# Redoing the preparation of a four-layer graph kernel: counts by ones, wide bf16 one-hot squares, and the first eight tiles fetched beside it

## The chip, the cores and the metric
The kernel runs on 1 core of a Trainium2 chip. The metric is device time in microseconds, the median of several runs. A profile is one execution recorded by the hardware profiler; its engines are PE (TensorE: PE for matmuls, PEld for weight loads), DVE (VectorE), ACT (ScalarE), POOL (GpSimd) and SP (SyncE, which issues DMAs).

## The reference
A graph of 10000 nodes with 512 features and 10000 edges (src, dst), sorted by dst, goes through four layers. After each one the result is added to the input and normalized by rows.
```python
# layer 0: message passing with edge features, a two-layer perceptron, batch norm
msg = relu(x[src] + edge_attr); agg = segment_sum(msg, dst, 10000)
h = x + agg;  h = x + (relu(h @ W1 + b1) @ W2 + b2)
h = (h - h.mean(0)) * rsqrt(h.var(0) + eps) * gamma + beta
# layer 1: edges and self-loops, weighted by degrees counted over src
out = relu(segment_sum(dis[row] * dis[col] * (x @ W.T + b)[row], col, n))
# layer 2: segments that begin at src: means over the segment that a node is in
seg = searchsorted(src, arange(n), 'right') - 1        # a search over src, which is not sorted
out = (segment_sum(x, seg) / counts)[seg]              # counts = dst - src + 1
# layer 3: edges and self-loops weighted by degrees counted over dst, two products
out = segment_sum(norm * (x @ W_conv)[row], col) ; out = (out + b_conv) @ W_lin + b_lin
```
So the kernel must count, on the chip, how many edges each node has as source and as target, where each tile of 128 nodes has its run of edges, and which leaf of the search each node ends at.

## The kernel before
Nodes lie in NT = 80 tiles of P = 128. One function, build, holds everything. It is written in phases; each has one instruction list per engine, and a barrier with a clearing of semaphores (end_phase) stands between phases.

The first phase is the **preparation** (lines 103 to 506). SyncE loads eight index arrays (L186). A node number n is split in a high part n >> 7 (its tile) and a low part n & 127 (its partition), for sources, targets and leaves (L270 to L288); the search along a fixed path is done with the arrays pth, pr and pl (L278 to L281). Then a loop runs over the 80 columns of edges (L297 to L309 on VectorE, L203 on GpSimd, L228 on ScalarE, L459 on TensorE). For each column the engines make one-hot rows: VectorE the target's low part (hot) and three f32 ones for the leaves (hot_leaf), GpSimd the source's low part, ScalarE both high parts (far and hot_high). TensorE adds their products into the PSUM tiles psS and psD (degrees by low and high part) and psL (leaf and count by high and low part). Four slots are in use.

After the loop comes a chain (L311 to L449), nearly all on VectorE, in which almost every instruction waits for the one before (step). Tile counts come out of psD by two small matmuls and give each tile's start (startc). GpSimd fetches each tile's run of edges (run_i, L219). VectorE turns it into fields (fld: source, edge and target index for the first 128 edges of the tile, A, and for the next 64, B, written twice over halves of 64). TensorE turns them, and VectorE writes them into IDX, dlA and dlB (L383 to L392). From L394 on come the leaf's scans and the segment keys, to the reciprocal at L449. A flag, mode, chooses another path (TablePass) for unsorted or crowded edges; with these inputs it is 0.

The second phase is the **first layer** (L671 to L1047). It allocates its tiles, loads w1, w2, b1 and the batch-norm columns (L746 to L749), clears gA, gB, mA and mB (L767, L768, L813, L814), and splits the weights in a rounded and a rest part (w1p, w2p; L937 on ScalarE, L831 on VectorE). Its main loop goes through 20 rounds q of four tiles, as a pipeline written out by hand (pipe), each engine with its own order of steps. GpSimd gathers, for a pair of tiles, x rows and edge rows: gA and mA for 128 edges, gB and mB for 64, twelve indirect DMAs a round (gather, L779 to L805). VectorE adds them (addA, addB) and makes one-hot rows; ScalarE rounds them (highA, highB), VectorE takes the rest (lowA, lowB); TensorE sums by node (sums, psA), turns (turn, psT) and multiplies (first, psG, L1017; second, psU, L1027). Stage numbers in the pipe calls are rounds of delay: the messages of round q are made in slot q, summed and turned in slot q + 1 and multiplied in slot q + 2. Two halves of gA and mA (2Q = 8 tiles) let GpSimd run two rounds ahead. The three other layers follow (from L1050), and the change doesn't touch them.

Of the kernel before, what the change touches and what calls it, by code (L numbers as in the profile page):

```python
# [49 lines left out]
def build(nc, x, ea, src_cols, dst_cols, runs, dst_steps, path, path_right, path_left,  # L50
          leaf_dst, leaf_src, dst_rows, w1, b1, w2, bn_cols, wt, b, wc, bc, wl, bl, out):
    ctx = ExitStack()
    with ctx:
# [18 lines left out]
        def rows(t):  # L72

            return bass.ds(t * P, P)
# [28 lines left out]

        ld = [sem(f"prep_load{i}") for i in range(10)]
        p_iota = sem("p_iota")
        p_dve = sem("p_dve")
        p_hot = sem("p_hot")
        p_hot_src = sem("p_hot_src")
        p_src_col = sem("p_src_col")
        p_far = sem("p_far")  # L110
        p_hot_high = sem("p_hot_high")
        p_src_seen = sem("p_src_seen")
        p_hot_used = sem("p_hot_used")
        p_run = sem("p_run")

        ev = {name: sem(name) for name in (
            "parts_in",
            "degrees_summed", "node_counts", "tile_counts", "tile_counts_in", "starts", "blocks_in", "flags_in",
            "flags_summed", "fields_in", "fields_turned", "lasts_in", "lasts_turned", "carries_in",
            "carries_turned", "rids_in", "last_rids_in", "last_rids_turned", "key_rows_in", "keys_turned",  # L120
            "columns_in", "columns_turned")}
        p_sqrt = sem("p_sqrt")
        with ExitStack() as s:
            iota_h = sb(s, "iota_h", [P, P], BF16)
            zeros_h = sb(s, "zeros_h", [P, D], BF16)
            sc = sb(s, "sc", [P, NT], I32)
# [5 lines left out]
            pm = sb(s, "pm", [P, NT, LEVELS])  # L132
# [5 lines left out]
            nodec_i = sb(s, "nodec_i", [P, NT], I32)  # L138
            node = sb(s, "node", [NT, P])
            nodec = sb(s, "nodec", [P, NT])  # L140
            tri = sb(s, "tri", [NT, NT])
            part_i = sb(s, "part_i", [P, 6, NT], I32)
            part = sb(s, "part", [P, 6, NT])
# [4 lines left out]
            leaf = sb(s, "leaf", [P, NT])  # L148
            count = sb(s, "count", [P, NT])
            SLOTS = 4  # L150
            src_col = sb(s, "src_col", [P, 2, SLOTS])
            hot_high = sb(s, "hot_high", [P, SLOTS, 2, NT], BF16)
            far = sb(s, "far", [P, SLOTS, 2, NT])
            hot = sb(s, "hot", [P, SLOTS, 2, P], BF16)
            hot_leaf = sb(s, "hot_leaf", [P, SLOTS, 3, P])
            deg = sb(s, "deg", [P, 2, NT])
            cntc = sb(s, "cntc", [NT, 1])
# [24 lines left out]

            with nc.Block() as block:
                @block.sync
                def _(sp):
                    for i, (to, of) in enumerate(((sc, src_cols), (dc, dst_cols), (steps, dst_steps), (pth, path),  # L186
                                                  (pr, path_right), (pl, path_left), (ldst, leaf_dst),
                                                  (lsrc, leaf_src))):
                        sp.dma_start(to[:], of).then_inc(ld[i], 16)

                    sp.wait_ge(ev["rids_in"], 1)
                    sp.dma_start(rid_dram, sg[:, 2, :]).then_inc(ld[8], 16)
                    sp.wait_ge(ld[8], 16)

                @block.gpsimd
                def _(pool):
# [3 lines left out]
                    nc.gpsimd.iota(nodec_i[:], [[P, NT]], base=0, channel_multiplier=1).then_inc(p_iota, 1)  # L200

                    pool.wait_ge(ev["parts_in"], 1)
                    with pool.Fori(0, NT // (2 * SLOTS)) as k:  # L203
                        for h in (0, 1):
                            c = k * 2 * SLOTS + h * SLOTS
                            nc.gpsimd.tensor_copy(src_col[:, h, :], part[:, 1, bass.ds(c, SLOTS)]
                                                  ).then_inc(p_src_col, 1)
                            pool.wait_ge(p_src_col, k * 2 + h + 1)
                            for u in range(SLOTS):
                                pool.wait_ge(p_hot_used, c + u + 1)  # L210
                                pool.nop().then_inc(p_src_seen, 1)
                                nc.gpsimd.tensor_scalar(hot[:, u, 0, :], iota_h[:], src_col[:, h, u:u + 1], None,
                                                        ALU.is_equal).then_inc(p_hot_src, 1)

# [7 lines left out]

                @block.scalar
                def _(act):

                    act.wait_ge(ev["parts_in"], 1)
                    act_steps = 16
                    with act.Fori(0, NT // act_steps) as k:  # L228
                        for j in range(act_steps):
                            c, u = k * act_steps + j, j % SLOTS  # L230
                            for i in range(2):
                                nc.scalar.activation(far[:, u, i, :], iota[:, 0:NT], ACT.Square, scale=-1.0,
                                                     bias=part[:, 2 * i, bass.ds(c, 1)]).then_inc(p_far, 1)
                            act.wait_ge(p_hot_used, c + 1)
                            act.wait_ge(p_far, c * 2 + 2)
                            nc.scalar.activation(hot_high[:, u, :, :], far[:, u, :, :], ACT.Relu, scale=-1.0,
                                                 bias=ones[:, 0:1]).then_inc(p_hot_high, 1)
# [5 lines left out]
                def _(dve):  # L243
# [9 lines left out]
                    V.memset(ones[:], 1.0)  # L253
                    V.memset(zeros_h[:], 0.0)
# [4 lines left out]
                    V.memset(hot[:], 0.0)  # L259
                    dve.wait_ge(p_iota, 4)  # L260
                    V.tensor_copy(iota[:], iota_i[:])
                    V.tensor_copy(iota_h[:], iota_i[:])
                    V.tensor_copy(pcol[:], pcol_i[:])
                    V.tensor_copy(node[:], node_i[:])
                    step(V.tensor_copy(nodec[:], nodec_i[:]))
                    V.tensor_scalar(ident[:], iota[:], pcol[:], None, ALU.is_equal)
                    V.tensor_scalar(tri[:], iota[0:NT, 0:NT], pcol[0:NT], None, ALU.is_gt)
                    V.tensor_scalar(leaf[:], nodec[:], 1.0, None, ALU.add)

                    for i, c in enumerate((sc, dc)):  # L270
                        dve.wait_ge(ld[i], 16)
                        V.tensor_scalar(part_i[:, 2 * i, :], c[:], 7, None, ALU.arith_shift_right)
                        V.tensor_scalar(part_i[:, 2 * i + 1, :], c[:], P - 1, None, ALU.bitwise_and)


                    for i in (3, 4, 5):
                        dve.wait_ge(ld[i], 16)
                    step(V.tensor_tensor(pm[:], pth[:], pr[:], ALU.mult))  # L278
                    step(V.tensor_reduce(low[:], pm[:], AX.X, ALU.max))
                    step(V.tensor_tensor(pm[:], pth[:], pl[:], ALU.add))  # L280
                    step(V.tensor_reduce(upp[:], pm[:], AX.X, ALU.min))  # L281

                    step(V.tensor_tensor(tmp[:], low[:], upp[:], ALU.is_ge))
                    step(V.scalar_tensor_tensor(out=low[:], in0=tmp[:], scalar=float(FAR), in1=low[:],
                                                op0=ALU.mult, op1=ALU.add))
                    step(V.tensor_copy(low_i[:], low[:]))
                    V.tensor_scalar(part_i[:, 4, :], low_i[:], 7, None, ALU.arith_shift_right)
# [1680 lines left out]
```

## Time and profile before
| | us |
|---|---|
| median of 3 runs | 1735.4 (1733.65 to 1737.02) |
| the profiled execution's own time | 1736.31 |
| its span, first to last instruction | 1734.5 |
| mean granted clock of TensorE, share of full | 0.942 |

| stage | from, to (us) | what goes on |
|---|---|---|
| loads and splitting | 0 to 17 | eight loads, the search path, high and low parts |
| one-hot loop | 17 to 102 | 80 columns on four engines |
| chain | 102 to 138.5 | starts, runs, fields, leaf scans, keys |
| first layer, filling | 139 to 195 | clears, weights, gathers, rounds 0 and 1 |
| first layer, steady, and the rest | from 195 | 20 rounds of products, then three layers |

A profile row of the timeline reads: start, duration, engine, line, operation, tile written <- tiles read, shapes, and in brackets how long the engine had been idle and what released it. A SPq or POOLq row is a DMA being issued.

### The profile page before, as it was taken

To read this page: it belongs to the slowest core of one execution; us is meant where nothing else is said; L and a number is where in the kernel's file an instruction comes from. 1 tells how busy PE (TensorE), PEld (TensorE's weight loads), DVE (VectorE), ACT (ScalarE), POOL (GpSimd) and SP (SyncE) were. 2 spreads that over 40 slices of the span, in tenths; PEclk is the share of its full clock that TensorE was granted. 3 is DMA by queue.
4 is the path that set the end of the run, shared out by engine and by line. 5 is a ranking of instruction groups with operands and counts; after the bars stand their busy time and mean duration, and the time that the engine had idled before them with its cause. 6 is when DMAs were issued, how large, how long until landed. Compare 5 with 4: busy or idle time off the path is not lost. (4 is left out here: it accounts for less than half of the span.)

```text
span 1734.5 us, 33025 instructions
## 1 busy us (share of the span) xinstructions
PE 1521.7 (88%) x6713; PEld 1072.8 (62%) x6713; DVE 1427.7 (82%) x3128; ACT 948.3 (55%) x1894; POOL 923.7 (53%) x1076
## 2 busy tenths in 40 slices
PE   4731699999999999948999997899997999969996
PEld 1310588888888888736887785334333777756553
DVE  7875688888888888549999995799996888848887
ACT  5931345455454545415666665688883333337776
POOL 4625775444455550015655552766532777767773
PEclk9965799999999999968999999999998999989998
DMA  1004474545545452235776673666641111114665
GB/s 45 0 4 150 118 207 139 166 140 150 148 144 164 142 153 60 61 115 182 229 225 214 220 233 123 205 193 190 193 146 39 50 49 49 50 54 147 190 192 173
DMA packets 152322, 236.42 MB, mean 136 GB/s; under 512 B 30371, under 2 KB 61715, under 8 KB 152272
## 3 DMA queue, kind: packets, MB, share of 16 engines
q1 hardware_dynamic: 119568, 169.01, 30.9%
q0 software_dynamic: 32704, 66.86, 13.5%
q8 instruction: 16, 0.26, 0.1%
q14 instruction: 34, 0.28, 0.1%
HBM read 203.18 MB, written 68.20 MB: 156 GB/s over the span
## 5 line engine op out<-in xcount | busy, mean ns | idle before, releaser
L1027 PE MATMUL psU<-w2p,gT 128*128 128x512 f32 x960 | 239.6, 402 | 2.2 <-DVE gT L876 2.2
L1017 PE MATMUL psG<-hT,w1p 128*128 128x512 f32 x960 | 235.1, 398 | 5.4 <-DVE hT L871 5.4
L1306 PE MATMUL n_psU<-wt_parts,n_xT 128*128 128x512 f32 x960 | 235.2, 394 | 0.0
L1017 PEld LDWEIGHTS psG<-hT,w1p 128*128 128x128 f32 x960 | 181.9, 190 | 49.2 <-issue 5.8
L1306 PEld LDWEIGHTS n_psU<-wt_parts,n_xT 128*128 128x128 f32 x960 | 181.8, 189 | 38.1
L1027 PEld LDWEIGHTS psU<-w2p,gT 128*128 128x128 f32 x960 | 177.1, 189 | 41.3 <-DVE gT L876 2.7
L774 POOL DMA_INDIRECT gA<-in_x,slotidx x80 | 92.4, 1155 | 173.7 <-issue 162.8
L1182 POOL TENSOR_TENSOR X<-X,aB 128x512 f32 (+1 forms) x80 | 110.7, 1387 | 138.2 <-DMA X<-d_dram 137.3
L972 ACT ACTIVATE sq<-ds,real 128x512 f32<-128x512 f32 x80 | 58.0, 725 | 125.3 <-DVE ds L884 125.3
L1382 POOL DMA_INDIRECT n_gA<-table,n_idx x80 | 87.0, 1087 | 57.8 <-issue 57.0
L1657 ACT ACTIVATE n_xT<-n_psT 128x512 f32<-128x512 f32 x80 | 47.8, 597 | 115.7 <-PE n_psT L1682 115.7
L1532 PE MATMUL n_psA<-n_gA,n_ohA 128*128 128x512 f32 x160 | 86.8, 625 | 18.9 <-DMA n_gB<-table,n_idx 16.4
L1611 POOL TENSOR_TENSOR X<-n_xn,cl 128x512 f32 (+1 forms) x80 | 102.3, 1279 | 0.4 <-DVE n_xn L1104 0.4
L774 POOL DMA_INDIRECT mA<-in_ea,slotidx x80 | 82.1, 1026 | 24.4 <-issue 24.1
L944 ACT ACTIVATE pA<-mA 128x512 fp32r<-128x512 f32 x80 | 50.3, 629 | 77.7 <-DVE mA L838 77.7
L1773 POOL DMA_INDIRECT n_gA<-table,n_idx x80 | 80.3, 1004 | 22.5 <-issue 17.7
L1219 DVE TENSOR_TENSOR n_x<-n_x,cB 128x512 f32<-128x512 f32 x80 | 84.9, 1061 | 7.8 <-DMA n_x<-in_x 7.8
L1904 PE MATMUL n_psO<-wls,n_aT 128*128 128x512 f32 x160 | 90.5, 650 | 0.0
L1280 ACT ACTIVATE n_h<-n_psU,dis 128x512 f32<-128x512 f32 x80 | 54.9, 686 | 63.3 <-PE n_psU L1306 58.5
L866 DVE TENSOR_TENSOR hs<-psA,xs 128x512 f32<-128x512 f32 x80 | 55.0, 689 | 38.4 <-PE psA L997 18.8
L1264 ACT ACTIVATE n_xn<-X,n_nb,n_rs 128x512 f32 (+1 forms) x80 | 65.1, 814 | 38.6 <-DVE n_nb L1243 38.5
L1540 PE MATMUL n_psF<-X,cB 128*128 (+1 forms) x160 | 82.9, 607 | 3.0 <-ACT X L1504 3.0
(332 smaller groups left out, 3994.9 us busy)
## 6 DMA issues: line engine op xcount, KB each, us to landing
xs<-in_x SPq DMA_DIRECT2D x80, 256.0 KB, 3.8
d_dram<-ds SPq DMA_DIRECT2D x80, 256.0 KB, 3.1
X<-d_dram SPq DMA_DIRECT2D x80, 256.0 KB, 3.6
n_x<-in_x SPq DMA_DIRECT2D x80, 256.0 KB, 3.0
table<-n_h SPq DMA_DIRECT2D x80, 256.0 KB, 3.1
n_y<-table SPq DMA_DIRECT2D x80, 256.0 KB
out_x<-n_xo SPq DMA_DIRECT2D x80, 256.0 KB
n_rid<-rid_dram SPq DMA_DIRECT2D x80, 64.0 KB, 2.9
```

The costliest lines, as they stand in the source:

```text
L774: pool.indirect_dma_start(out=into, out_offset=None, in_=table, in_offset=bass.IndirectOffsetOnAxis(ap=slotidx[:, v, field:field + 1], axi ...
L1017: last_one = mm(psG[m % 2][:, :], w1p[:, i, c, f], hT[:, j, c, :], start=c + i + j == 0, stop=c + i == DC)
L1027: last_one = mm(psU[u % 2][:, :], gT[:, i, c, f], w2p[:, j, c, :], start=c + i + j == 0, stop=c + i == DC)
L1182: nc.gpsimd.tensor_tensor(state(t), state(t), aB[:], ALU.mult).then_inc(da_in, 1)
L1219: V.tensor_tensor(xl[:, u % 2, :], xl[:, u % 2, :], cB[:], ALU.add).then_inc(xc_in, 1)
L1306: last_one = mm(psU[u % 2][:, :], xT[:, u % 2, i, f], wp[:, j, c, :], start=False, stop=c + i == DC)
L1382: pool.indirect_dma_start(out=into, out_offset=None, in_=table, in_offset=bass.IndirectOffsetOnAxis(ap=slotidx[:, c, k, field:field + 1], ...
L1532: mm(psA[u % 4][:, :], ohA[:, u % Q, :], gA[:, u, :], start=True, stop=False)
L1540: mm(psF[:, :], kh[:, u % 2, :], state(t), start=first_one, stop=last_one).then_inc(F_done, 1)
L1611: nc.gpsimd.tensor_tensor(state(t), xn[:, u % 2, :], cl[:], ALU.add).then_inc(X_in, 1)
L1773: pool.indirect_dma_start(out=into, out_offset=None, in_=table, in_offset=bass.IndirectOffsetOnAxis(ap=slotidx[:, c, k, field:field + 1], ...
L1904: mm(psO[u % 4][:, :], aT[:, u % Q, :], ws[:], start=True, stop=True).then_inc(O_done, 1)
```

## The change
- The loop over 80 columns is replaced by wide squares: a tile [128, values, 16] in bf16 holds, for 16 columns of edges at once, a one-hot row over 80 or 128 values, the column being the innermost index. VectorE makes one by comparing iota_w (each value 16 times, written once by ScalarE) with 16 parts spread over the values. TensorE takes one column of it as an operand by a step of 16 elements.
- The targets' high squares (dst_hi, five chunks) are made first and kept. TensorE multiplies each of their 80 columns by a matrix of ones: the counts by tile, on all partitions (psX). A mask and a sum along the row (below) give startc; the two small matmuls are gone.
- The chain from the runs to IDX follows at once. VectorE does the path's sums while the runs are fetched. The B fields are computed once and copied.
- The degrees and leaves come after the indices: low squares (lo, two buffers) are the stationary side, high squares the moving one. The leaves take one matmul of 4 x 80 columns for each column of edges: leaf_hi times four weights, in leaf_w (one buffer), one of them by ScalarE.
- The leaf sums then have nodes on partitions; an addition and two transposes give the old layout.
- The first layer's weights, inputs and messages are allocated ahead of the preparation. SyncE loads w1, w2, b1, the batch-norm columns and eight tiles of x there; ScalarE clears gA, mA, gB and mB and rounds the weights; VectorE subtracts; GpSimd issues the 24 gathers of rounds 0 and 1 as soon as IDX is written.
- The first layer leaves out what was done. For mode 1 it restores what the table pass needs.
```diff
-                    with pool.Fori(0, NT // (2 * SLOTS)) as k:
...
+                    for i, (to, of) in enumerate(((dc, dst_cols), (sc, src_cols), (steps, dst_steps), (pth, path),
...
+                    sp.dma_start(ds[:], w1.rearrange("(c p) n -> p c n", p=P)).then_inc(w_ld[0], 16)
...
+                    for t in range(2 * Q):
+                        sp.dma_start(xs[:, t, :], x[rows(t), :]).then_inc(xs_ld[t], 16)
...
+                    pool.wait_ge(clear, 4)
+                    pool.wait_ge(ev["index_A"], 1)
+                    for k in range(Q):
+                        for u in (0, 1):
+                            fetch(gA[:, 2 * k + u, :], x, k, SRC_A + u, gA_ld[2 * k + u])
+                        for u in (0, 1):
+                            fetch(mA[:, 2 * k + u, :], ea, k, EID_A + u, mA_ld[2 * k + u])
+                        if k == 0:
+                            pool.wait_ge(ev["index_B"], 1)
+                        fetch(gB[:, k, :], x, k, SRC_B, gB_ld[k])
+                        fetch(mB[:, k, :], ea, k, EID_B, mB_ld[k])
...
+                    for to in (gA, mA, gB, mB):
...
+                    for k in range(NCH):
+                        act.wait_ge(leaf_hi_in, k + 1)
+                        if k >= 1:
+                            act.wait_ge(lo_used, 2 * NCH + k)
+                        nc.scalar.activation(leaf_w[:, 0, :, :], leaf_hi[:, k % 2, :, :], ACT.Copy,
+                                             scale=pcol1[:, 0:1]).then_inc(leaf_0_in, 1)
...
+                    for k in range(NCH):
+                        V.tensor_tensor(dst_hi[:, k, :, :], iota_w[:, 0:NT, :], over_values(part_h[:, 2, chunk(k)], NT),
+                                        ALU.is_equal).then_inc(dst_hi_in, 1)
...
+                    step(V.tensor_tensor(below[:], tri[:], psX[0:NT, 0:NT], ALU.mult))
+                    step(V.tensor_reduce(startc[:], below[:], AX.X, ALU.add))
...
+                    def low_hots(i, field, k):
+                        if i >= 2:
+                            dve.wait_ge(lo_used, i - 1)
+                        V.tensor_tensor(lo[:, i % 2, :, :], iota_w[:], over_values(part_h[:, field, chunk(k)], P),
+                                        ALU.is_equal).then_inc(lo_in, 1)
...
+                    for k in range(NCH):
+                        low_hots(k, 3, k)
+                    for k in range(NCH):
+                        low_hots(NCH + k, 1, k)
+                        if k >= 2:
+                            dve.wait_ge(lo_used, NCH + k - 1)
+                        V.tensor_tensor(src_hi[:, k % 2, :, :], iota_w[:, 0:NT, :],
+                                        over_values(part_h[:, 0, chunk(k)], NT), ALU.is_equal).then_inc(src_hi_in, 1)
+                    for k in range(NCH):
...
+                        V.tensor_tensor(leaf_hi[:, k % 2, :, :], iota_w[:, 0:NT, :],
+                                        over_values(part_h[:, 4, chunk(k)], NT), ALU.is_equal).then_inc(leaf_hi_in, 1)
+                        low_hots(2 * NCH + k, 5, k)
+                        dve.wait_ge(leaf_hi_in, k + 1)
+                        if k >= 1:
+                            dve.wait_ge(lo_used, 2 * NCH + k)
+                        for f in range(3):
+                            V.tensor_tensor(leaf_w[:, (2, 1, 3)[f], :, :], leaf_hi[:, k % 2, :, :],
+                                            over_values(weight[:, f, chunk(k)], NT), ALU.mult).then_inc(leaf_1_in, 1)
+                    for i, (w, of) in enumerate(((w1p, ds), (w2p, hs))):
+                        dve.wait_ge(w_hi, i + 1)
+                        V.tensor_tensor(w[:, 1, :, :], of[:], w[:, 0, :, :], ALU.subtract)
...
+                            mm(psX[:, 0:NT], ones_h[:], dst_hi[:, k, :, j], start=False, stop=False)
...
+                            last_one = mm(psD[:, 0:NT], lo[:, k % 2, :, j], dst_hi[:, k, :, j], start=False, stop=False)
...
+                            last_one = mm(psS[:, 0:NT], lo[:, i % 2, :, j], src_hi[:, k % 2, :, j],
+                                          start=False, stop=False)
...
+                            last_one = mm(psL[:, 0:4 * NT], lo[:, i % 2, :, j],
+                                          leaf_w[:, :, :, j].rearrange("p f v -> p (f v)"), start=False, stop=False)
```

## Rows read from the trace of the kernel before
**Rows 1.** The page: its line of busy times, and one group of costliest instructions.
```profile
PE 1521.7 (88%) x6713; PEld 1072.8 (62%) x6713; DVE 1427.7 (82%) x3128; ACT 948.3 (55%) x1894; POOL 923.7 (53%) x1076
...
L774 POOL DMA_INDIRECT gA<-in_x,slotidx x80 | 92.4, 1155 | 173.7 <-issue 162.8
```
**Rows 2.** Windows: length, busy us by engine PE, PEld, DVE, ACT, POOL; clock; DMA.
```profile
17.00:102.00 85.00, 61.25 (x323) 27.07 (x323) 74.47 (x320) 82.26 (x246) 54.59 (x100) 0.92 0.00 0
102.00:139.00 37.00, 6.25 (x34) 4.49 (x33) 24.25 (x97) 0.62 (x2) 1.14 (x1) 0.53 0.02 6
...
158.30:195.10 36.80, 11.26 (x32) 7.75 (x33) 23.08 (x44) 9.50 (x16) 27.37 (x27) 0.55 0.41 110
195.10:225.00 29.90, 29.89 (x128) 24.30 (x129) 20.86 (x38) 12.42 (x21) 21.90 (x23) 0.92 0.50 138
```
**Rows 3.** Timeline of all engines, start of the first layer.
```profile
142.13 3.47 DVE L813 MEMSET mA<- 128x4096 f32 x1 [3.60 <-issue]
...
145.34 1.91 ACT L937 ACTIVATE w1p<-ds 128x2048 fp32r<-128x2048 f32 x1 [42.40 <-DMA ds<-in_w]
...
149.56 2.67 POOL L774 DMA_INDIRECT gA<-in_x,slotidx  x1 [0.96 <-POOL slotidx L789]
...
152.53 1.83 POOL L774 DMA_INDIRECT gA<-in_x,slotidx  x1 [0.30 <-issue]
...
195.11 5.09 PE L1017 MATMUL psG<-hT,w1p 128*128 128x512 f32 x12 [5.43 <-DVE hT L871]
```
**Rows 4.** Timeline, the chain behind the loop.
```profile
103.66 0.15 DVE L319 COPY startc<-psY 80x1 f32<-80x1 f32 x1 [0.40 <-PE psY L476]
...
104.67 1.14 POOL L219 DMA_INDIRECT run_i<-in_runs,start_i  x1 [5.82 <-DVE start_i L322]
...
108.03 0.36 DVE L334 CAST run<-run_i 80x386 f32<-80x386 int32 x1 [1.86 <-DMA run_i<-in_runs,start_i]
...
117.22 0.22 DVE L372 TENSOR_TENSOR fld<-run,vld 80x64 f32<-80x64 f32 x1
...
119.93 0.52 DVE L385 CAST IDX<-psY 128x80 int32<-128x80 f32 x2 [1.21 <-PE psZ L483]
...
122.26 0.42 DVE L394 COPY sg<-psL 80x256 f32<-80x256 f32 x1
...
137.87 0.66 DVE L449 RECIPROCAL rcnt<-psX 128x80 f32<-128x80 f32 x1
```
**Rows 5.** Timeline, VectorE operations with two sources and with one.
```profile
9.15 1.33 DVE L278 TENSOR_TENSOR pm<-pth,pr 128x1120 f32<-128x1120 int32 x1 [5.07 <-DMA pl<-in_path_left]
...
15.13 0.20 DVE L286 CAST low_i<-low 128x80 int32<-128x80 f32 x1
...
16.10 0.41 DVE L294 CAST part<-part_i 128x480 f32<-128x480 int32 x1
...
149.00 2.29 DVE L831 TENSOR_TENSOR w1p<-ds,w1p 128x2048 fp32r<-128x2048 f32 x1
...
151.21 2.29 DVE L831 TENSOR_TENSOR w2p<-hs,w2p 128x2048 fp32r<-128x2048 f32 x1
```
**Rows 6.** Timeline, TensorE: matmuls of 80 columns early and late in the loop, transposes.
```profile
20.29 0.27 PE L464 MATMUL psS<-hot_high,hot 128*128 128x80 bf16 x1
...
20.36 0.27 PE L465 MATMUL psD<-hot_high,hot 128*128 128x80 bf16 x1
...
98.24 0.20 PE L464 MATMUL psS<-hot_high,hot 128*128 128x80 bf16 x1 [0.26 <-ACT hot_high L236]
...
98.27 0.20 PE L465 MATMUL psD<-hot_high,hot 128*128 128x80 bf16 x1
...
180.82 1.89 PE L1006 MATMUL psT<-ident,hs 128*128 128x128 f32 x8
```
**Rows 7.** Timeline, the first iota, and a table load of ScalarE.
```profile
0.87 0.23 POOL L197 IOTA iota_i<- 128x128 int32 x1 [0.41 <-POOLq L1960]
...
16.77 1.28 ACT L232 ACT_TABLE_LOAD   x1 [16.77 <-DVEq L295]
```

More of the change, by code:

```diff
@@ L199, in _ @@
                     nc.gpsimd.iota(node_i[:], [[1, P]], base=0, channel_multiplier=P).then_inc(p_iota, 1)
-                    nc.gpsimd.iota(nodec_i[:], [[P, NT]], base=0, channel_multiplier=1).then_inc(p_iota, 1)
-                    pool.wait_ge(ev["parts_in"], 1)
-                    with pool.Fori(0, NT // (2 * SLOTS)) as k:
[L204 to L213, printed above, removed]
+                    nc.gpsimd.iota(column_i[:], [[P, NT]], base=0, channel_multiplier=0).then_inc(p_iota, 1)
                     pool.wait_ge(ev["blocks_in"], 1)
@@ L223, in _ @@
                 @block.scalar
                 def _(act):
[L226 to L237, printed above, removed]
+                    act.wait_ge(p_iota, 1)
@@ L276, in _ @@
[L276 to L285, printed above, removed]
@@ new lines, in _, with parts @@
+                    for t in range(N // P, NT):
+                        V.tensor_scalar(real[:, t:t + 1], pcol[:], float(N - t * P), None, ALU.is_lt)
+                    def parts(of, i):
+                        V.tensor_scalar(part_i[:, i, :], of[:], 7, None, ALU.arith_shift_right)
+                        step(V.tensor_scalar(part_i[:, i + 1, :], of[:], P - 1, None, ALU.bitwise_and))
+                        step(V.tensor_copy(part_h[:, i:i + 2, :], part_i[:, i:i + 2, :]))
+                    dve.wait_ge(ld[0], 16)
@@ new lines, in _ @@
+                    parts(dc, 2)
+                    dve.wait_ge(wide_in, 1)
+                    for k in range(NCH):
+                        V.tensor_tensor(dst_hi[:, k, :, :], iota_w[:, 0:NT, :], over_values(part_h[:, 2, chunk(k)], NT),
+                                        ALU.is_equal).then_inc(dst_hi_in, 1)
+                    dve.wait_ge(ld[1], 16)
+                    parts(sc, 0)
+                    dve.wait_ge(ld[2], 16)
+                    step(V.tensor_tensor(dcmp[:], steps[:, 0:NT], steps[:, 1:NT + 1], ALU.is_gt))
@@ L316, in _ @@
+                    step(V.tensor_reduce(flags[:, 0:1], dcmp[:], AX.X, ALU.max))
+                    for i in (3, 4):
+                        dve.wait_ge(ld[i], 16)
+                    step(V.tensor_tensor(pr[:], pth[:], pr[:], ALU.mult))
                     dve.wait_ge(ev["tile_counts"], 1)
-                    V.tensor_copy(cntc[:], psX[0:NT, 0:1]).then_inc(ev["tile_counts_in"], 1)
-                    dve.wait_ge(ev["starts"], 1)
-                    step(V.tensor_copy(startc[:], psY[0:NT, 0:1]))
+                    step(V.tensor_tensor(below[:], tri[:], psX[0:NT, 0:NT], ALU.mult))
@@ new lines, in _ @@
+                    step(V.tensor_tensor(tmp[:], low[:], upp[:], ALU.is_ge))
+                    step(V.scalar_tensor_tensor(out=low[:], in0=tmp[:], scalar=float(FAR), in1=low[:],
+                                                op0=ALU.mult, op1=ALU.add))
+                    step(V.tensor_copy(low_i[:], low[:]))
+                    parts(low_i, 4)
+                    for i in (6, 7):
+                        dve.wait_ge(ld[i], 16)
+                    step(V.tensor_tensor(tmp[:], ldst[:], lsrc[:], ALU.subtract))
@@ L477, in _, with targets @@
+                    def targets(k):
+                        pe.wait_ge(lo_in, k + 1)
+                        for j in range(CH):
+                            last_one = mm(psD[:, 0:NT], lo[:, k % 2, :, j], dst_hi[:, k, :, j], start=False, stop=False)
+                        last_one.then_inc(lo_used, 1)
                     pe.wait_ge(ev["flags_in"], 1)
```

358 lines of the change are left out of this document (201 added, 157 removed).

## The prediction
> **What bounds the kernel now.** I read the page's busy times first: TensorE is busy for 88% of the span [rows 1], so most of the kernel is bound by matmuls which the change leaves alone. Then the windows by stage [rows 2]. In the steady first layer TensorE is busy for 29.89 of 29.90 us at a granted clock of 0.92. The stretches ahead of it are another thing. The reader is to see three of them there. The one-hot loop takes 85 us and no other stage runs beside it. Then 37 us in which TensorE is busy for 6.25 us at half clock: a chain of small VectorE steps, each behind the one before. Then the first layer's filling up to the first matmul into psG at 195.11 [rows 3], in whose last 36.8 us VectorE is busy for 23.08 us and TensorE for 11.26 us, while GpSimd issues gathers. Everything up to 195.11 is serial: what the change takes off there comes off the end, as the rounds after it keep TensorE full and are not changed. So I need only one number, the new time of that first psG matmul. The old preparation ends at 138.53 (137.87 plus 0.66, [rows 4]), so the first layer needs 56.6 us from there.
>
> **Prices.** A VectorE operation with two 4-byte sources takes 2.29 us for 2048 columns and 1.33 us for 1120 [rows 5]: 1.03 ns a column, two values of 4 bytes read each. One such source takes 0.41 us for 480 columns and 0.20 for 80 [rows 5]: 0.52 ns a column, one value of 4 bytes. Both are 7.7 bytes read per ns. The new wide squares have two bf16 sources, 4 bytes a column; no row shows such an operation. The bounds are 0.52 and 1.03 ns a column. I take 0.52, since the byte rate is what the two rows share. Of two in a row the second starts 0.08 us before the first ends (149.00 plus 2.29, and 151.21, [rows 5]), and some 0.15 us of each is not by column. That makes 0.74 us for 80x16 = 1280 columns (1.40 at the full price) and 1.14 us for 2048 (2.21). The Trainium skill (VectorE: DVE Perf Modes, the perf-mode tier table) has 1224 ns for a bf16 tensor_tensor of 2048 columns; by it the sum would be the same.
>
> On TensorE two bf16 matmuls of 80 columns, each with its own weight load, start 0.07 us apart early in the loop and 0.03 apart later [rows 6]: 0.83 ns a column, which is 1.2 GHz, and 0.42, which is 2.4 GHz. All these read contiguous columns. The new ones read every 16th value, both as moving and as stationary side, and no row shows that. The far row is the f32 transposes, eight in 1.89 us, 0.236 each, 1.84 ns a column at half clock [rows 6]. I take contiguous prices and keep p, the ns per column, as the open quantity.
>
> **The change, step by step.** Times are from the span's start.
> 1. ScalarE spreads the iota: first iota written at 1.1, a table load of 1.28 [rows 7], a copy of 2048 columns at 1.91 [rows 3]: 4.4. The new memsets and casts on VectorE end before that.
> 2. Five high squares of the targets, 5 x 0.74 = 3.7: 8.1. Source parts 0.65, sortedness flags 0.55, the path product 1.36 [rows 5]: 10.7. TensorE's 80 counting matmuls follow by chunks of 16 and end 1.1 us after the last square, at 9.2: nothing.
> 3. Mask and reduction 0.55, then three small steps and the issue as now (103.66 to 104.67, [rows 4]), 1.5 together: 12.2. The gather of runs takes 3.4 us (104.67 to 108.03), beside which VectorE does the three path operations it had done before (4.0 us, three times the 1.33 of [rows 5]). In flight with it are now 4 MB of weights and inputs which SyncE issues ahead: 0 to 3 us, I take 1.5. Runs in use at 17.5. Of the old loop, 85 us, nothing is left ahead of this.
> 4. Run to fields is 10.7 us now (108.03 to 118.72). The second half's six steps (117.22 to 118.72, 1.5 us) become one copy of 0.3: 9.5, to 27.0. Three transposes 0.7 and two casts 0.55: source and edge indices at 28.3, the B indices at 29.3.
> 5. GpSimd now issues 24 gathers from 28.3. It stands ahead of nothing in its queue. Apart, one costs 1.155 on average [rows 1] plus 0.30 to the next: 35 us. Beside a two-source VectorE operation two took 2.67 and 1.83 [rows 3]; at 2.97 for every one they end at 28.3 + 71.3 = 99.6, just under the end found below. I cost it at nothing: the cover is 0.3 us if each takes as long as the worst row, and 36 us by the mean.
> 6. Keys 1.1, the leaf's integer parts and weights 2.9 (fifteen small steps of 0.2 to 0.25): 33.3.
> 7. Target degrees: five chunks; VectorE 1.14 each, TensorE 16 x 0.07 = 1.1 plus the hand-over: 1.3 each, 6.5: 39.8. Source degrees: 1.14 + 0.74 each on VectorE, 9.4: 49.2.
> 8. Leaves. The weighted square has one buffer: VectorE waits with its three products (2.2 us) until TensorE has read the chunk before. TensorE's 16 matmuls of 320 columns take 2.1 us at 2.4 GHz and 4.3 at 1.2. TensorE will stand still for 2.2 us in each round, so I take the mean, 3.2. The next high and low squares (1.88) hide in it. So 4.1 + 4 x (2.2 + 0.3 + 3.2) = 26.9: 76.1. ScalarE's part (1280 columns, about 1.3) fits beside the products.
> 9. The two subtractions for the weights' low halves, moved here, 2 x 2.21 = 4.4, cover TensorE's last chunk (3.2): 80.5. Degrees, leaf sums and their two transposes 1.8: 82.3. The tail from the copy of sg to the last reciprocal is unchanged, 122.26 to 138.53 [rows 4], 16.3: 98.6. Two reciprocals of 0.66 moved to the end, 1.3: 99.9.
> 10. First layer: 3.6 us to its first VectorE operation [rows 3] stay; the memsets of 3.5 and 1.8 us and the subtractions are gone, one of 0.5 is left: 104.0. Eight tiles lie ready, so GpSimd no longer sets the pace of rounds 0 and 1, and VectorE does. Their VectorE work is 23.1 us; the old stretch took 36.8 [rows 2]. By order of issue I find 11.2 for round 0 (a low part waits 0.8 us for ScalarE's high part, and there is little else to do) and 15.3 for round 1: 26.5, so psG starts at 130.5. GpSimd meanwhile fetches round 2 in about 19 us and is not late for it. Round 2 starts at half clock as it did, 0.92 on average.
>
> The step from 195.1 to 130.5 is 64.6 us. Against its own time the profiled run (span 1734.5, time 1736.3) would come to 1671.7; the median of the runs shown is 0.9 lower: 1735.4 - 64.6 = **1670.8 us**. Of the gain 38.6 us is preparation and 26.0 the filling.
>
> **Rivals.**
> (a) VectorE pays the full price for the wide squares. For: every two-source row does. Dearer by 3.3 in step 2, 4.6 and 8.7 in step 7; a leaf round becomes 3 x 1.40 + 3.61 = 7.8, 12.2 more. Together 28.8: 1699.6.
> (b) TensorE sets the pace, since it reads with a stride. With p ns a column: counting 6.4p instead of 5.5, targets 6.4p instead of 6.5, sources 6.4p instead of 9.4, four leaf waits 20.5p instead of 12.8, the last chunk 5.1p instead of 4.4. The sum is 44.8p - 38.6. At p = 0.83 it is nothing; at 1.67 (four times the fast row, near the f32 transposes' 1.84) it is 36.2 more: 1707.0. The Trainium skill (SBUF — State Buffer, the note on cachelines in the section on Door 1) says that accesses which each fall in a new line of 16 bytes pay a penalty, as all of these do at 32 bytes apart.
> (c) Slower than before: the same place, but beyond the point at which the gain is eaten, 44.8p - 38.6 = 64.6, p = 2.30, or 0.18 us for a matmul of 80 columns. At four times the half-clock row, p = 3.3, it is 109 more: 1780. Against it: even 4-byte transposes do 1.84.
> (d) VectorE and GpSimd hold one another up. For: the gather of 2.67 us ended 0.9 us after a VectorE operation did [rows 3, 5]. If each of 24 gathers also held VectorE for its 1.0 us, that is 24 more: 1694.8. Against: the second subtraction took 2.29 like the first with a gather beside it [rows 5]. If instead the gathers alone were held for two operations each, some 5 us apiece, the preparation would end at 148 and not 99.9: 1719. The Trainium skill (SBUF — State Buffer, SBUF: two separate sides) has the pair of ports as an exclusive lock against which a two-source operation counts; the two long gathers agree.
>
> **How the numbers follow.** Forecast 0.60; (a) 0.10; (b) up to p = 1.7, 0.16; (d) 0.08; between, so that little changes, 0.02; (c) 0.04. The forecast's own range: 1661 if leaves run at full clock (4.4 less), the transfers do not crowd (1.5), targets go at VectorE's pace (0.8) and the filling has no wait (3.4); and some 14 us above, if TensorE stays at half clock (4.4) and the filling keeps ten of its old 36.8: 1660 to 1685. To leave out no more than 2 in 10 it must take in (a), (d) and (b) up to 1.67: **1660 to 1707**. A measurement of this kernel can tell about 0.2%, 3.5 us. Faster 0.93, same 0.02, slower 0.05, the last being (c) and 0.01 for what I don't see.
>
> **What would show it.** A wide square of 1280 columns at 0.8 us (right) or 1.5 (rival a). Counting matmuls 0.035 to 0.07 apart (right), 0.13 or more (b). The gather of runs at about 12 and its data in use at 17.5. The first of 24 gathers at 28.3, the last before the end, spaced 1.3 to 3.0. Leaf rounds 5.7 us apart. Last VectorE operation of the preparation at 99.9, first matmul into psG at 130.5, and after it the same distances as before. It is wrong if sixteen strided matmuls outlast their squares, if the end waits for GpSimd, or if the later layers take another time with other addresses and another start.

## The result and the profile after
The kernel with the change takes 1711.6 us (median of 4 runs, 1708.1 to 1715.6) against 1736.2 for the kernel before in the same session (1733.7 to 1738.6): a ratio of 0.9861, with an interval of 0.9840 to 0.9881. It is faster, by 24.6 us or 1.4%. The forecast was 1670.8 with a range up to 1707.0, so it missed, and on the side of rival (b).

The profiled execution took 1712.7 us, its span 1710.9. First the page's line of busy times, then windows of the same stages as [rows 2] (length, busy us by engine PE, PEld, DVE, ACT, POOL with instruction counts; clock; DMA share; GB/s): counting, degrees, leaves, the tail, the filling and the first full round. The clock column's 1.00 up to 142.5 is not to be taken at its word; the last section says why.
```profile
PE 1545.7 (90%) x6713; PEld 1088.6 (64%) x6713; DVE 1390.3 (81%) x2853; ACT 887.7 (52%) x1660; POOL 864.6 (51%) x970
```
```profile
2.00:17.00 15.00, 12.61 (x85) 10.49 (x85) 7.82 (x26) 14.99 (x8) 0.00 (x0) 1.00 0.97 330
32.00:69.00 37.00, 28.85 (x174) 25.16 (x173) 26.95 (x46) 1.37 (x1) 28.16 (x24) 1.00 0.39 113
69.00:124.00 55.00, 44.30 (x76) 10.55 (x74) 20.01 (x24) 7.07 (x6) 0.74 (x1) 1.00 0.01 2
124.00:142.50 18.50, 4.62 (x23) 2.93 (x23) 11.76 (x43) 0.00 (x0) 0.00 (x0) 1.00 0.01 4
142.50:170.50 28.00, 10.48 (x32) 7.54 (x32) 22.64 (x45) 9.72 (x16) 15.05 (x17) 0.93 0.25 73
170.60:201.20 30.60, 30.60 (x128) 24.77 (x129) 21.07 (x38) 12.37 (x20) 19.78 (x21) 0.90 0.49 137
```
TensorE did as many instructions as before (6713) and was busy for 24 us longer. In the leaves' 55 us it is busy for 44.3 us with 76 matmuls and VectorE for 20.0. The timeline says what that busy time is (start, duration, engine, line, operation, tiles, shapes, count, and the idle time ahead with what ended it):
```profile
4.07 3.77 DVE L336 TENSOR_TENSOR dst_hi<-iota_w,part_h 128x1280 bf16<-128x1280 bf16 x5 [0.22 <-ACT iota_w L275]
4.96 11.89 PE L558 MATMUL psX<-dst_hi,ones_h 128*128 128x80 bf16 x80 [1.95 <-DVE dst_hi L336]
17.02 0.23 DVE L349 TENSOR_TENSOR below<-tri,psX 80x80 f32<-80x80 f32 x1 [6.78 <-PE psX L551]
18.37 1.06 POOL L251 DMA_INDIRECT run_i<-in_runs,start_i  x1 [16.85 <-DVE start_i L353]
22.05 0.36 DVE L368 CAST run<-run_i 80x386 f32<-80x386 int32 x1
33.83 1.02 POOL L256 DMA_INDIRECT gA<-in_x,IDX  x1 [14.40 <-DVEq L420]
38.37 2.36 DVE L360 TENSOR_TENSOR lo<-iota_w,part_h 128x2048 bf16<-128x2048 bf16 x2
39.65 12.45 PE L564 MATMUL psD<-dst_hi,lo 128*128 128x80 bf16 x80 [6.95 <-DVE lo L360]
51.92 12.42 PE L583 MATMUL psS<-src_hi,lo 128*128 128x80 bf16 x80
64.16 0.25 PE L551 MATMUL psD<-zeros_h 128*128 128x80 bf16 x1
68.74 0.99 POOL L256 DMA_INDIRECT mB<-in_ea,IDX  x1 [0.30 <-issue]
77.69 9.47 PE L594 MATMUL psL<-leaf_w,lo 128*128 128x320 bf16 x16 [2.55 <-DVE leaf_w L471]
87.27 2.30 DVE L471 TENSOR_TENSOR leaf_w<-dst_hi,weight 128x1280 bf16<-128x1280 bf16 x3 [7.85 <-PE psL L594]
89.71 9.47 PE L594 MATMUL psL<-leaf_w,lo 128*128 128x320 bf16 x16 [2.55 <-DVE leaf_w L471]
124.95 0.42 DVE L486 COPY sg<-psY 80x256 f32<-80x256 f32 x1 [0.74 <-PE psY L600]
141.83 0.59 DVE L544 RECIPROCAL dis<-deg 128x80 f32<-128x80 f32 x1
145.53 0.63 DVE L940 TENSOR_TENSOR mA<-mA,gA 128x512 f32<-128x512 f32 x1
170.59 5.49 PE L1114 MATMUL psG<-hT,w1p 128*128 128x512 f32 x12 [4.46 <-DVE hT L973]
```
A counting matmul of 80 columns takes 11.89 / 80 = 0.149 us, where those in the old loop started 0.03 to 0.07 apart [rows 6]. One of 320 columns takes 9.47 / 16 = 0.592. Both are 1.85 ns a column. VectorE's idle time names TensorE: 6.78 us before the mask, 7.85 before each of the last four rounds of products. The squares themselves cost what was forecast: 3.77 us for five.

The preparation ends at 142.42 (141.83 plus 0.59), where it had ended at 138.53: it became 3.9 us longer. The first layer's filling went from 56.6 us to 28.2. Together that is 24.5 us less, by which the first psG matmul moved, from 195.11 to 170.59. The profiled time outside this stretch is 1542.1, against 1541.2 before: but for 0.9 us the change of time lies ahead of psG, as forecast.

### The profile page after: what moved, and what is told of

It is laid out like the page before. It is cut to its first block and busy times, and to the rows that moved or that the text cites. A ratio compares the mean times of both kernels' runs of the same rounds, so it can differ in the third digit from the quotient of the medians.

```text
span 1710.9 us, 31176 instructions
## 1 busy us (share of the span) xinstructions
PE 1545.7 (90%) x6713; PEld 1088.6 (64%) x6713; DVE 1390.3 (81%) x2853; ACT 887.7 (52%) x1660; POOL 864.6 (51%) x970
## 5 line engine op out<-in xcount | busy, mean ns | idle before, releaser
L1404 PEld LDWEIGHTS n_psU<-wt_parts,n_xT 128*128 128x128 f32 x960 | 181.9, 190 | 38.4
L881 POOL DMA_INDIRECT gA<-in_x,slotidx x72 | 82.7, 1149 | 186.9 <-DVE pA L955 172.2
L968 DVE TENSOR_TENSOR hs<-psA,xs 128x512 f32<-128x512 f32 x80 | 55.0, 688 | 39.8 <-PE psA L1096 19.7
L881 POOL DMA_INDIRECT mA<-in_ea,slotidx x72 | 73.6, 1022 | 21.9 <-issue 21.9
```

Source lines behind the costliest of these rows:

```text
L881: pool.indirect_dma_start(out=into, out_offset=None, in_=table, in_offset=bass.IndirectOffsetOnAxis(ap=slotidx[:, v, field:field + 1], axi ...
L1404: last_one = mm(psU[u % 2][:, :], xT[:, u % 2, i, f], wp[:, j, c, :], start=False, stop=c + i == DC)
```

## The experiments
**Columns in groups of 4.** The innermost index of every square is 4 columns and not 16, so a matmul's operands step by 8 bytes and not by 32. The wide operations stay as large. All kernels below that name a step differ in CV (high squares, the moving side) and CL (low squares, the stationary side).
```diff
-            dst_hi = sb(s, "dst_hi", [P, NCH, NT, CH], BF16)
-            lo = sb(s, "lo", [P, 2, P, CH], BF16)
+            dst_hi = sb(s, "dst_hi", [P, NCH, CH // CV, NT, CV], BF16)
+            lo = sb(s, "lo", [P, 2, CH // CL, P, CL], BF16)
...
-                            last_one = mm(psD[:, 0:NT], lo[:, k % 2, :, j], dst_hi[:, k, :, j], start=False, stop=False)
+                            last_one = mm(psD[:, 0:NT], lo[:, k % 2, j // CL, :, j % CL], dst_hi[:, k, j // CV, :, j % CV], start=False, stop=False)
```


> All wide squares with groups of 4 columns innermost in place of 16, so TensorE reads both sides 8 bytes apart and not 32; VectorE's operations keep their size. Theory A (a moving column that lies alone in its line of memory costs 1.85 ns): matmuls of 80 columns go from 0.152 to 0.067 us, of 320 from 0.59 to 0.27 at half clock; counting ends 5.6 us earlier, targets 6, sources 3, each leaf round 12.0 to 6.9, the last chunk 5.2: some 40 us, about 1671 us. Theory B (weight loads with a step cost it) says the same here. Theory C (any step costs it): 1711. Wide squares stay at 0.82 and 1.23 us.

Measured: 1678.1 us (1676.5 to 1679.0), ratio to before 0.9667 (0.9651 to 0.9684). From its timeline:
```profile
4.77 6.06 PE L565 MATMUL psX<-dst_hi,ones_h 128*128 128x80 bf16 x80 [1.76 <-DVE dst_hi L343]
36.21 6.81 PE L571 MATMUL psD<-dst_hi,lo 128*128 128x80 bf16 x80 [6.95 <-DVE lo L367]
69.80 4.74 PE L601 MATMUL psL<-leaf_w,lo 128*128 128x320 bf16 x16 [2.55 <-DVE leaf_w L478]
```
The same matmuls take half as long (0.93 ns a column of the leaves), and the first psG matmul comes at 136.14, 34.5 us sooner. That is what the step of 32 bytes costs above one of 8. Little else changed: ScalarE's iota_w is smaller in this layout, so the squares start 0.2 us sooner. Theory A had 1671, some 7 us less. Part of that is the leaf matmul, 0.296 us where it had 0.27; another 2.6 us went at the runs, issued 6.0 us sooner (12.32) but in use only 3.4 sooner (18.62).

**Groups of 8** (16 bytes apart), one run.
```diff
-            CL, CV = 4, 4
+            CL, CV = 8, 8
```


> Groups of 8 columns, 16 bytes apart. Theory A: still one column in each 16-byte piece, so 0.152 us for 80 columns and 0.59 for 320, about 1711. If the price grows gradually with the step: between, some 0.11 us and about 1690.

Measured: 1713.2 us. The price is back:
```profile
4.78 11.63 PE L565 MATMUL psX<-dst_hi,ones_h 128*128 128x80 bf16 x80 [1.76 <-DVE dst_hi L343]
76.73 9.29 PE L601 MATMUL psL<-leaf_w,lo 128*128 128x320 bf16 x16 [2.55 <-DVE leaf_w L478]
```
1.81 ns a column at 16 bytes, 1.85 at 32. From 8 to 16 bytes it doubles; beyond that it hardly rises.

**Only the moving side in groups of 4**, the stationary side still 32 bytes apart; one run.
```diff
-            CL, CV = 4, 4
+            CL, CV = 16, 4
```


> Only the high squares (the moving side) in groups of 4; the low squares (weights) keep a step of 16. Theory A: like step4, about 1671 us (0.9 us more for a second iota of ScalarE ahead of the first square). Theory B: 0.15 us for 80 columns where the weights have the step (targets, sources, leaves), 0.07 for the counting matmuls, whose weights are contiguous: about 1706.

Measured: 1675.7 us.
```profile
71.52 4.80 PE L603 MATMUL psL<-leaf_w,lo 128*128 128x320 bf16 x16 [2.55 <-DVE leaf_w L480]
```
Sixteen leaf matmuls take 4.80 us against 4.74 with both sides close together. Sixteen of the sources' 80 columns take 1.44 against 1.37. So the stationary side's step costs next to nothing while its load runs beside a matmul; the price is that of the moving side. The theory that the weight loads are dear falls.

**The moving side contiguous.** VectorE then writes each square with the values innermost, and its second source stands still along them; one run.
```diff
-            CL, CV = 4, 4
+            CL, CV = 16, 1
```


> High squares with the value innermost: moving side contiguous, weights at a step of 16. Theory A: matmuls of 80 columns 0.067 us, of 320 0.27. VectorE then spreads one part over values with a step of 0: at the full price 1.40 us for 1280 columns in place of 0.82, leaf rounds 8.8 us, about 1686; at the half price about 1671. Theory B: matmuls as in the changed kernel and 14 us more from VectorE, 1725.

Measured: 1692.6 us, some 7 above what I expected. Groups of 4 had come out 7 above its own expectation, from which this one was reckoned. Between the two kernels psG moves by 14.7 us (136.14 to 150.84), where 15 was expected.
```profile
4.23 7.10 DVE L345 TENSOR_TENSOR dst_hi<-iota_v,part_h 128x1280 bf16<-128x1280 bf16 x5 [0.38 <-ACT iota_v L284]
5.78 1.25 PE L567 MATMUL psX<-dst_hi,ones_h 128*128 128x80 bf16 x16 [2.77 <-DVE dst_hi L345]
45.08 1.49 DVE L465 TENSOR_TENSOR src_hi<-iota_v,part_h 128x1280 bf16<-128x1280 bf16 x1
```
TensorE now keeps up with the squares, but the squares cost 1.42 to 1.49 us and not 0.82: the full price that rival (a) had named, here for a source that doesn't move. So a contiguous layout is no cure: it hands the bound to VectorE. The layout has to serve both, which is why groups of a few columns are the thing to look at.

**Two buffers for the weighted square**, at 32 bytes (one run) and at 8 (four runs). The second buffer lies over the path arrays, which are dead by then.
```diff
+            with ExitStack() as over:
+                pth = sb(over, "pth", [P, NT, LEVELS], I32)
...
+            leaf_w1 = sb(s, "leaf_w1", [P, CH // 4, 4, NT, 4], BF16)
...
-                        if k >= 1:
-                            dve.wait_ge(lo_used, 2 * NCH + k)
+                        if k >= 2:
+                            dve.wait_ge(lo_used, 2 * NCH + k - 1)
```


> The changed kernel (step of 16) with the second buffer. Rounds of 12.0 become TensorE's 9.5: 4 x 2.5 = 10 us less, 1702. If the forecast had missed by the buffer's wait and not by the step, the round would fall to 6 or 7 and the time to about 1690.

> step4 with a second buffer for the leaves' weighted squares (over the path arrays, which are done with), so VectorE's three products need not wait for TensorE. If that wait is the rest of a leaf round (7.28 us in step4: 4.74 matmuls, 2.55 idle of TensorE), a round becomes TensorE's 4.75 and four rounds give 10 us: 1668. If something else holds the round, 1678.

Measured: 1698.4 at 32 bytes. At 8 bytes 1668.3 (1663.4 to 1670.2), ratio 0.9605 (0.9581 to 0.9630). One row of each, in that order:
```profile
65.66 46.64 PE L604 MATMUL psL<-leaf_w,lo 128*128 128x320 bf16 x80 [1.19 <-DVE leaf_w L481]
```
```profile
55.76 23.07 PE L604 MATMUL psL<-leaf_w,lo 128*128 128x320 bf16 x80 [2.57 <-DVE leaf_w L481]
```
All 80 leaf matmuls run without a gap. What that wins is the wait: psG starts at 159.67 and not at 170.59, 10.9 us sooner, about four gaps of 2.55. At 8 bytes it is 125.85 against 136.14, 10.3. The single buffer is a cost of its own, foreseen in step 8, and not the main one.

**Is it the clock?** Sixteen matmuls of 512 contiguous columns are added ahead of the degrees, into a PSUM tile that nobody reads, at 32 and at 8 bytes (the latter with two buffers); one run each.
```diff
+                    for _ in range(16):
+                        mm(psW[:, :], ones_h[:], iota_w[:].rearrange("p v c -> p (v c)")[:, 0:D], start=True, stop=True)
```


> The changed kernel with 16 extra contiguous matmuls of 512 columns (6.8 us at half clock) into a spare PSUM tile, in TensorE's idle time ahead of the targets, to raise the granted clock before the matmuls with a step. Theory memory (the line's price is in ns): 0.152 us for 80 columns also at 2.4 GHz, about 1712. Theory clock (2.2 cycles a column): 0.076 while the clock is up, 6 us less or more, 1690 to 1706.

> step4_two_buffers with the 16 extra contiguous matmuls ahead of the targets. If at a step of 8 bytes the price is the array's own, the leaves' chunks fall from 4.6 to 2.3 us while the clock stays up, VectorE's 4.1 sets the round: 3 to 5 us less, 1664. If the clock falls again as with a step of 32 bytes, or the price is the memory's, 1668.

Measured: 1713.2 and 1666.1 us, both without gain: the first psG matmul is at 170.62 (170.59 without them) and at 125.91 (125.85). At 32 bytes, three windows (columns as above), the first within the added matmuls and two behind them, then two rows of the timeline:
```profile
36.00:38.00 2.00, 2.00 (x9) 0.74 (x7) 1.79 (x9) 0.00 (x0) 1.39 (x3) 1.00 0.63 200
39.80:43.40 3.60, 3.60 (x25) 3.47 (x25) 1.99 (x2) 0.00 (x0) 2.69 (x4) 1.00 0.16 44
44.00:47.60 3.60, 3.60 (x25) 3.48 (x24) 1.59 (x2) 0.00 (x0) 2.69 (x4) 0.50 0.62 197
```
```profile
32.91 5.41 PE L585 MATMUL psW<-iota_w,ones_h 128*128 128x512 bf16 x15 [0.22 <-issue]
39.65 12.44 PE L572 MATMUL psD<-dst_hi,lo 128*128 128x80 bf16 x80 [1.33 <-DVE lo L368]
```
In the first window nine matmuls of 512 contiguous columns take 2 us, 0.43 ns a column, so the clock was up. Of the strided matmuls TensorE then has 25 in 3.6 us at a granted clock of 1.00, and 25 in 3.6 us at 0.50. Their price doesn't follow the clock. At 8 bytes it doesn't either. Of the leaf matmuls it has 8 in 2 us at 0.50 and at 1.00 (windows of the kernel with two buffers and nothing added), and with the added matmuls the rows are as long as without:
```profile
56.00:58.00 2.00, 2.00 (x8) 0.88 (x7) 2.00 (x3) 1.36 (x1) 1.70 (x2) 0.50 0.28 100
60.00:62.00 2.00, 2.00 (x8) 0.81 (x7) 1.89 (x3) 1.36 (x1) 1.56 (x2) 1.00 0.52 131
```
```profile
36.83 6.79 PE L575 MATMUL psD<-dst_hi,lo 128*128 128x80 bf16 x80 [2.44 <-DVE lo L371]
55.84 23.08 PE L607 MATMUL psL<-leaf_w,lo 128*128 128x320 bf16 x80 [2.56 <-DVE leaf_w L482]
```
6.79 and 23.08 us; without the added matmuls it was 6.78 and 23.07.

**Groups of 2** (4 bytes apart), two buffers; one run.
```diff
-            CL, CV = 4, 4
+            CL, CV = 2, 2
```


> step4_two_buffers with groups of 2 columns: 4 bytes apart on TensorE, four columns in each 16-byte piece. If only one column or more in a piece counts, matmuls stay at 0.076 us for 80 columns and 0.29 for 320, 1668. If the price still falls with the step, 0.067 and 0.27, 2 us less. VectorE's squares, in runs of two elements, stay at 0.82 and 1.23 if pairs are all that counts; at 1.49 and 2.29 otherwise, 1690.

Measured: 1661.3 us.
```profile
59.64 1.22 DVE L370 TENSOR_TENSOR lo<-iota_w,part_h 128x2048 bf16<-128x2048 bf16 x1
63.21 2.40 PE L604 MATMUL psL<-leaf_w,lo 128*128 128x320 bf16 x16 [0.94 <-DVE leaf_w L481]
67.28 2.44 PE L604 MATMUL psL<-leaf_w,lo 128*128 128x320 bf16 x16 [1.68 <-DVE leaf_w L481]
```
Sixteen leaf matmuls take 2.40 us, 0.47 ns a column, near the 0.42 of the contiguous ones at 2.4 GHz [rows 6]; the granted clock is 1.00 from 62 to 76 us. It is this that I had not expected: I had 0.27 us for each, and they took 0.15. At a granted clock of 0.50 they gain little: sixteen of 80 columns take 1.22 us (44 to 52 us), against 1.37 at 8 bytes. So a step of 4 bytes follows the clock, and a step of 8 costs about what a contiguous column costs at half clock. The leaf rounds start 4.07 us apart, and the idle time ahead of them names VectorE. TensorE is out of it, while VectorE still pays only 1.22 us for 2048 columns. The first psG matmul is at 122.99.

**The first eight tiles' gathers put back** to the start of the first layer; the early loads, clears and weights stay. 32 bytes, one buffer, five runs.
```diff
-                    for k in range(Q):
-                        for u in (0, 1):
-                            fetch(gA[:, 2 * k + u, :], x, k, SRC_A + u, gA_ld[2 * k + u])
...
+                    for k in range(Q):
+                        for u in (0, 1):
+                            early(gA[:, 2 * k + u, :], x, k, SRC_A + u, gA_ld[2 * k + u])
```


> The changed kernel with the 24 gathers of rounds 0 and 1 issued at the start of the first layer and not beside the preparation; loads, clears and weights stay early. If the fetching ahead is what made the filling shorter (28 us for 57), GpSimd's 24 gathers at 1.3 us set its pace again: first psG matmul some 46 us after the first gather as before, 19 us later than in the changed kernel, 1731. If the early loads and clears did it: 1712.

Measured: 1727.9 us (1726.7 to 1730.8), ratio 0.9953 (0.9932 to 0.9974).
```profile
141.59 0.59 DVE L539 RECIPROCAL dis<-deg 128x80 f32<-128x80 f32 x1
177.00 1.02 POOL L873 DMA_INDIRECT mB<-in_ea,IDX  x1 [0.30 <-issue]
184.50 0.79 PE L1121 MATMUL psG<-hT,w1p 128*128 128x512 f32 x1 [5.32 <-DVE hT L980]
```
Without gathers beside it the preparation ends at 142.18 and not at 142.42. So 24 gathers beside VectorE's work cost the preparation 0.24 us, and rival (d) is out. VectorE waited for TensorE in much of that stretch, which could have hidden a cost; but its squares of 2048 columns take 1.22 to 1.23 us with and without gathers beside them, and still 1.22 in groups of 2, where VectorE hardly waits and the gathers run beside it. The filling takes 42.3 us, against 28.2 with early gathers and 56.6 before: the gathers are worth 14.1 us, and 14.3 of the gain are in the filling without them, where the loads, clears and weights were moved too (which of these it was stays open). I had expected psG 19 us later; it came 13.9 later, at 184.50, 40.5 us after the first gather and not 46.

**The 4 MB of loads behind the runs.** SyncE issues the weights and inputs only when the runs' gather has landed; 8 bytes, two buffers, one run.
```diff
+                    sp.wait_ge(p_run, 16)
                     sp.dma_start(ds[:], w1.rearrange("(c p) n -> p c n", p=P)).then_inc(w_ld[0], 16)
```


> step4_two_buffers with SyncE's loads of weights and inputs held until the gather of runs has landed. There the gather took 6.3 us from issue to use, 3.4 in the kernel before. If the 4 MB beside it are the cause, it is back to 3.4 to 4.1 (VectorE's three path operations) and the first index comes 2.1 us earlier: 1666. If not, 1668 or, should weights or inputs come late, more.

Measured: 1664.0 us. The runs in use with the loads ahead, then behind:
```profile
12.32 1.06 POOL L261 DMA_INDIRECT run_i<-in_runs,start_i  x1 [10.80 <-DVE start_i L363]
19.08 0.36 DVE L378 CAST run<-run_i 80x386 f32<-80x386 int32 x1 [3.10 <-DMA run_i<-in_runs,start_i]
```
```profile
12.32 1.06 POOL L262 DMA_INDIRECT run_i<-in_runs,start_i  x1 [10.81 <-DVE start_i L364]
16.02 0.36 DVE L379 CAST run<-run_i 80x386 f32<-80x386 int32 x1
```
Issued at the same moment, the runs are used 3.1 us sooner, and VectorE no longer waits for them. The first psG matmul is at 122.88 and not at 125.85. Read the gain there: the whole times (1664.0, and a median of 1668.3 whose profiled run took 1663.4) are too far spread to show 3 us.

**All of it together**: 4 bytes, two buffers, loads behind the runs; five runs.

> Columns in groups of 2 (innermost step 4 bytes), two buffers for the weighted square, and SyncE issues the 4 MB of weights and inputs only once the runs have landed; nothing else. My theory (VectorE's squares set the pace where the step is 4 bytes; the loads crowd the runs' gather): squares stay at 0.82 and 1.22 us, counting ends as with step 4 bytes and two buffers, the gather of runs is issued at 11.5, and its data are in use at about 15.1 instead of 18.91, as with loads behind runs at 8 bytes (12.32 to 16.02); leaf rounds 4.1 us apart; first psG matmul some 3.5 us ahead of 122.99, at 119.5; time 1661.3 - 3.5 = about 1658. A rival: with less work left ahead of the end, the weights and inputs that now start later come too late for the first layer, so that psG is held by a DMA or by ScalarE's rounding and stays at 123: about 1661. If the jump to full clock in the leaf rounds was a thing of one run, the leaf rounds are at 4.6 us and the time is 1662 or above.

Measured: 1658.5 us (1657.9 to 1660.8), ratio to before 0.9555 (0.9541 to 0.9569), the best of all, 53 us under the kernel with the change as it was.
```profile
15.14 0.36 DVE L379 CAST run<-run_i 80x386 f32<-80x386 int32 x1
67.69 2.40 PE L605 MATMUL psL<-leaf_w,lo 128*128 128x320 bf16 x16 [1.63 <-DVE leaf_w L482]
119.33 5.49 PE L1125 MATMUL psG<-hT,w1p 128*128 128x512 f32 x12 [4.46 <-DVE hT L984]
```
The runs are in use at 15.14, the leaf rounds are 4.1 us apart with 2.40 us of matmuls as before, so the full clock in them was no matter of one run, and psG starts at 119.33. From 170.59 that is 51.3 us: 34.5 by the step of 8 bytes, 10.3 by the second buffer, 2.9 by the step of 4, 3.7 by the loads.

## Why the prediction was wrong
It missed in one quantity, **p, the price of a strided column on TensorE**, which steps 2, 7 and 8 took at the contiguous value. In step 2 "TensorE's 80 counting matmuls follow by chunks of 16 and end 1.1 us after the last square": they took 0.149 us each, not 0.07, and end 9 us after it. Rival (b) is what happened. The measured 1.85 put into its own formula gives 44.8 x 1.85 - 38.6 = 44.3 us more, 1715.1, and 1711.6 was measured; of the 3.5 between, 2.4 are the filling. The runs settle the cause: with the step at 8 bytes 34.5 us come back; added matmuls that raise the clock bring none; the stationary side's step costs nothing worth naming.

Two choices made it a miss. I gave contiguous prices the largest chance though no row had a stride, and what the Trainium skill says under rival (b) (SBUF — State Buffer, the note on cachelines in the section on Door 1), a penalty for each access in a new line of 16 bytes, spoke against them. And I ended the range at p = 1.67, "four times the fast row", when the same sentence named the f32 transposes' 1.84 [rows 6] as the far row. With that as the end the range would have reached 1714.6 and held the time. The range also left out the 1719 that rival (d) names for gathers held for two operations each, though it claims to take (d) in; held by that, it would have been right for a wrong reason.

Point by point, forecast against measured:
- **Up to the indices** (steps 1 to 4): the B indices at 29.3, measured 34.0. The iota and the squares are as forecast; TensorE's counting (p) makes the runs be issued at 18.37, not 12.2. From issue to use they took 3.7 us here, and VectorE took them up without a wait: the loads were issued at the start, and at 18 us the crowding of step 3 (1.5 us by my estimate) did not show. In the kernels that issue sooner it is 6.8 us against 3.7, so it is 3.1 when it shows.
- **The gathers** (step 5): nothing, right. They run from 33.83 to 69.73, 1.5 us apart on average, and end 73 us ahead of the preparation's end. 0.24 us is what they cost the preparation. The two long ones of [rows 3] were no measure for 24.
- **Degrees** (step 7): forecast 15.9 us; from the first low square at 38.4 to TensorE's last matmul at 64.1 it is 25.7. The targets' and the sources' 160 matmuls follow one another without a gap, 0.15 us each. VectorE's squares, forecast at 1.14, took 1.23.
- **Leaves and what covers them** (steps 8 and 9): forecast 31.3 us, measured 59.1 (64.1 to 123.2). Five chunks of 9.47 and four gaps of 2.55. The gap was forecast (2.2 plus 0.3); the chunk was put at 3.2. The rounds are 12.0 us apart, not 5.7. This is the largest term: 27.8 of the 42.5 us by which the preparation overran.
- **The tail** (step 9): 82.3 to 99.9 forecast, 17.6 us; 124.95 to 142.42, 17.5. Right.
- **The filling** (step 10): 30.6 us forecast, 28.2 measured, the one gain that came in full and 2.4 better.
- **Rival (a)**: false for this layout. A square of 1280 columns takes 0.75 us in a row of five, 0.82 alone. The Trainium skill (VectorE: DVE Perf Modes, the perf-mode tier table) has 1224 ns for 2048 bf16 columns with two sources; the trace agrees with 1.22 to 1.23. With one source standing still along the innermost index the price was 1.42 in a row of five and 1.48 to 1.49 alone.

The net of it: 42.5 us lost in the preparation and 2.4 won in the filling are 40.1; 170.6 is that far above the forecast 130.5. So a preparation that was to be 38.6 us shorter came out 3.9 longer, and the change won only by what it moved beside it.

## What to carry to other kernels
A layout that makes one engine's work wide gives the next engine a step: price both. Here a few columns innermost (2 or 4) kept VectorE's half price. TensorE got the contiguous price back with 2, within 0.05 ns, and paid twice that with 4 and four times with 16; with 1 it was VectorE that paid nearly twice as much. And where the forecast rests on a price that no row shows, let the range go out to the farthest row that you name for it.

## What was not expected of the hardware
- The moving side of a bf16 matmul cost, per column, 0.42 or 0.83 ns contiguous by clock [rows 6], 0.47 at 4 bytes apart with the clock at 1.00, 0.90 at 8 (23.07 us for 80 x 320), 1.81 at 16 and 1.85 at 32. At 8 and 16 bytes that is 1.80 and 1.81 ns for each 16 bytes passed over (at 4 bytes 1.88, where it hardly exceeds the contiguous column), and 32 bytes cost little more than 16. The Trainium skill (SBUF — State Buffer, the note on cachelines in the section on Door 1) has lines of 16 bytes, full bandwidth from two hits in a line on, and a penalty for an access in a new line. The trace agrees that 16 and 32 bytes are alike and dear; it disagrees on two hits, since two values in 16 bytes (8 bytes apart) still cost twice the contiguous column at 2.4 GHz, though little more than the one at 1.2.
- The clock doesn't help matmuls at a step of 8 bytes or more, and those at 32 bytes didn't keep it. In the kernel with the extra matmuls at 32 bytes the granted clock was 1.00 from 39.8 to 43.4 us and 0.50 from 44 on, while the strided matmuls kept TensorE busy for 3.60 of 3.60 us in both windows. The leaf matmuls at 8 bytes with two buffers began at 0.50 and had 1.00 from 60 us to their end at 78.8.
- The granted clock reads 1.00 in every window of the changed kernel up to 142.5, although a contiguous matmul of 80 columns took 0.25 us at 64.16, longer than the 0.20 at full clock and near the 0.27 at half [rows 6]. In this stretch the durations say more than that column; so the kernel's higher mean clock (0.971 against 0.942) is no sign of a faster TensorE.
